# Keys' context of an attention in two parts, and a selective scan with one instruction per state: a two-layer megakernel on one Trainium2 core

## The chip, the cores and the metric

The kernel runs on 1 core of one Trainium2 chip. The metric is the device time of one execution in microseconds, lower is better. Before the change: 777.52 us, the median of 3 runs (776.18 to 780.73). The profiled execution took 777.78 us, with a span of 776.0 us from the first to the last instruction.

## What is computed

Two blocks of an adaptively normed transformer act on 2048 tokens of width 128. Each block takes a layer norm with shift and scale, an attention-like part, a gated addition to x, another norm, and a mixture of experts with a gated addition.

```
# block 0, attention part: a selective scan, 256 channels, 16 states each
u, res = split(x @ W_in + b_in);  u = silu(conv3(u) + conv_b)
dt, Bm, Cm = split(u @ W_x);      delta = softplus(dt @ W_dt + b_dt);  A = -exp(A_log)
h_t = exp(delta_t * A) * h_(t-1) + delta_t * B_t * u_t      # for each channel d and state n
y_t = sum over n of h_t * C_t;    out = (y * silu(res)) @ W_out + b_out
# block 1, attention part: linear attention with random features, 16 heads of 64, 32 features
dd = (64 ** -0.25 * q) @ P.T;     diag = sum(q * q) / 2 / 8
qp = ratio * (exp(dd - diag - max over m of dd) + 1e-4)      # queries: maximum of each token and head
kp = ratio * (exp(dd - diag - max of all dd) + 1e-4)         # keys: ONE maximum over tokens, heads, features
ctx = kp.T @ v;  D_inv = 1 / (qp @ sum of kp over tokens);   out = (qp @ ctx * D_inv) @ Wo + bo
# both blocks: mixture of 8 experts, the best 2 for each token, silu(x W1) * (x W3) @ W2
```

## The kernel before

Tokens lie along the free axis, 4 chunks (NC) of 512 (CH), each of 4 tiles of 128; NT is 16 tiles. Each stage is one Block: every engine has its own instruction stream in it, semaphores order them, and at the block's end all engines meet at a barrier. The stages: constants and modulation, first layer norm (`layernorm`), `scan_inputs`, `scan`, experts 0 (`moe`), whose block also holds the features of block 1's attention (`front`, as its tail), `attention`, and experts 1 (`moe`). All orders are written out by hand; there is no planner.

**Semaphores.** `clear` emits, on GpSimd, the clearing of the semaphores of past stages and frees their numbers. It is called between two blocks: ahead of the experts 0 (in `moe`) and ahead of attention's block.

**The scan** (`scan`). For each chunk c and state n, over two halves j of the channels (HV = 2, 128 partitions each): ScalarE writes exp(delta * A) into PSUM (L1220, one instruction a half; a ring of RA = 2 states, 4 banks). VectorE makes the input term u * B (L1293), reading B from a PSUM bank into which TensorE has spread it over all partitions (L1119). For five states (POOL_N = 4, 6, 9, 11, 14) GpSimd makes the term (L1256), three states ahead. VectorE runs the scan along the tokens (L1307, one instruction a half), starting from the last column of the chunk before. GpSimd multiplies the states by C (L1268), which SP has loaded (L1102, ring of 4), and TensorE adds the products up in PSUM, four states later (L1127). The input term of state n + 1 stands between the two halves of scan n. There is one bank for the spread B, so the spread of the next term waits for the term before. In TensorE's order each n has: spread, sums of y of n - 4, and at n = 4, 8 and 12 the projection, the centring and the variance of the chunk before. In VectorE's order the gate of y (L1281) of the chunk before follows scan 1, the addition to x follows scan 6.

**The features** (`front`). For each tile k, TensorE projects k and q with split weights (L70 to L72) and makes the features; ScalarE squares (L1546) and takes exponentials of the tile before (L1552, L1554); GpSimd folds the squares (L1595); VectorE sums, takes maxima and subtracts (L1612 to L1628). The key features `fk` are taken with the maximum of each token, whose negative is kept in `kneg_t`. `hx` holds the tokens of h in rows (L1568).

**Attention** (`attention`). VectorE finds the least of `kneg_t` over all tokens, through a turn and a spread on TensorE (L1747, L1835, L1837). ScalarE makes the weight of each token `kw` (L1914) and scales all 16 tiles of `hx` with it (L1917); TensorE sums hx.T @ fk over the tiles (L1841), while VectorE sums the weighted `fk` (L1765). Then, in TensorE's order, the column sums (L1845), the context (L1849) out of `gt`, and the product with Wo (L1856); ScalarE makes `gt` and `ksum` out of PSUM. VectorE then weighs the queries with `ksum` (L1784) and the tiles go through turns, projection, norm and rows (`RowsOut`). SP stores the rows for the gathers of the experts 1 and, at the end of its stream, waits for these stores (L1737), as their buffer belongs to the block.

## Time and profile before

| | us |
|---|---|
| median of 3 runs | 777.52 |
| profiled execution | 777.78 |
| its span | 776.0 |
| VectorE busy | 512.2 (66%) |
| TensorE matmuls busy | 563.3 (73%) |
| ScalarE busy | 350.2 (45%) |
| GpSimd busy | 424.1 (55%) |

Times in the rows are microseconds from the span's start, unless marked ns. PE is TensorE's matmuls, PEld its weight loads, DVE VectorE, ACT ScalarE, POOL GpSimd, SP SyncE; a "q" behind the name is the engine's instruction queue. L1307 is line 1307 of the kernel. A row of a timeline has start, time, engine, line, operation, what it writes and reads, shapes and count, and in brackets how long its engine sat idle before it and who ended that. PEclk is TensorE's granted clock, as a share of full speed (1.00 is 2.4 GHz, 0.50 is 1.2 GHz). Shares of busy time are means over stages with different limits; a stage is read by its own rows.

### The profile page before, as it was taken

What the parts mean: (1) busy time and instruction counts of PE and PEld (TensorE: products, weight loads), DVE (VectorE), ACT (ScalarE), POOL (GpSimd) and SP (SyncE); (2) the same over time, 40 slices, a digit from 0 to 9 for tenths busy, and PEclk for the clock granted to TensorE, in tenths of its full rate; (3) what the DMA queues carried; (4) which work ended last, traced back from release to release, by engine and by line L of the source; (5) the groups of instructions that cost most, each with busy time, mean ns of one, the idle gap of its engine ahead of it and who ended that gap; (6) DMA issues with size and microseconds to landing.
All of it is one profiled execution on the core that took longest, in us unless ns stands there. A gap on an engine that the chain in (4) does not pass through costs nothing. (4 is left out here: it accounts for less than half of the span.)

```text
span 776.0 us, 8207 instructions
## 1 busy us (share of the span) xinstructions
PE 563.3 (73%) x2334; PEld 356.7 (46%) x2334; DVE 512.2 (66%) x802; ACT 350.2 (45%) x610; POOL 424.1 (55%) x341
## 2 busy tenths in 40 slices
PE   6681587776777785189899779999578815777774
PEld 4230132322222233166677657777247614656664
DVE  3575999999999993734434437889849555333331
ACT  4677644353453433134444226778533622343330
POOL 1062799898997991147777415567000003776670
PEclk9895689999999997589999989999699965999998
DMA  4000756334445313911111220000500000111115
GB/s 125 3 8 4 136 113 117 100 90 112 105 103 112 98 54 101 341 39 45 49 49 56 72 68 1 1 0 1 163 0 1 28 27 21 47 54 44 46 50 171
DMA packets 43978, 53.44 MB, mean 69 GB/s; under 512 B 6304, under 2 KB 28896, under 8 KB 43552
## 3 DMA queue, kind: packets, MB, share of 16 engines
...
q14 instruction: 21, 0.17, 0.1%
...
## 5 line engine op out<-in xcount | busy, mean ns | idle before, releaser
L1127 PE MATMUL PS<-prod,ident 128*128 128x512 f32 x256 | 136.1, 662 | 34.2 <-POOL prod L1268 29.7
L1268 POOL TENSOR_TENSOR prod<-st,cs 128x1024 f32<-128x1024 f32 x64 | 149.2, 2360 | 17.5 <-DVE st L1307 17.5
L1307 DVE TENSOR_TENSOR_SCAN st<-PS,st,db 128x512 f32<-128x512 f32 x128 | 156.0, 1275 | 0.0
L1220 ACT ACTIVATE PS<-delta,a_neg 128x512 f32<-128x512 f32 x128 | 88.0, 690 | 108.6 <-DVE st L1307 108.6
L558 POOL DMA_INDIRECT xb_f<-h_rows_f,src_f x78 | 75.7, 971 | 56.9 <-DVE src_f L658 33.8
L462 PE MATMUL PS<-expert_w,xt_f 128*128 x312 | 104.5, 460 | 0.1
L566 POOL DMA_INDIRECT y_rows_f<-ob_f,dest_f x78 | 77.5, 994 | 49.3 <-DVE ob_f L686 31.6
L1127 PEld LDWEIGHTS PS<-prod,ident 128*128 128x128 f32 x256 | 50.1, 206 | 97.9 <-POOL prod L1268 49.4
L681 DVE TENSOR_TENSOR hid_f<-sg_f,PS 128x352 f32<-128x352 f32 (+1 forms) x78 | 36.8, 471 | 71.2 <-PE PS L462 50.9
L521 ACT ACTIVATE sg_f<-PS 128x352 f32<-128x352 f32 (+1 forms) x78 | 33.0, 424 | 102.0 <-PE PS L462 102.0
L1595 POOL TENSOR_TENSOR half<-sq 128x512 f32<-128x512 f32 x32 | 41.3, 1295 | 52.7 <-ACT sq L1546 51.6
L462 PEld LDWEIGHTS PS<-expert_w,xt_f 128*128 128x128 f32 x312 | 57.1, 204 | 15.2 <-issue 1.6
L479 PE MATMUL PS<-expert_w,hidt_f 128*128 x390 | 57.9, 280 | 1.6 <-DVE ob_f L686 1.6
L455 PE MATMUL PS<-ident,xb_f 128*128 128x128 f32 x78 | 25.6, 328 | 43.0 <-DMA xb_f<-h_rows_f,src_f 34.6
L1293 DVE TENSOR_TENSOR db<-u,PS 128x1024 f32<-128x1024 f32 x44 | 53.0, 1205 | 0.0
L479 PEld LDWEIGHTS PS<-expert_w,hidt_f 128*128 128x128 f32 x390 | 51.0, 196 | 2.3 <-issue 2.3
L546 POOL MEMSET cum_f<- 128x1 f32 x2 | 0.2, 98 | 94.6 <-POOLq L1670 77.2
L674 DVE COPY xt_f<-PS 128x128 f32<-128x128 f32 x78 | 22.5, 288 | 40.2 <-PE PS L455 39.6
L528 ACT ACTIVATE hidt_f<-PS 128x384 f32<-128x384 f32 (+1 forms) x78 | 34.1, 437 | 31.0 <-PE PS L470 31.0
L1256 POOL TENSOR_TENSOR db<-u,bb 128x1024 f32<-128x1024 f32 x20 | 47.3, 2363 | 0.0
L1119 PE MATMUL PS<-bc_split,sel 96*128 96x512 bf16 x44 | 18.4, 419 | 36.8 <-DVE db L1293 22.2
L1546 ACT ACTIVATE sq<-PS 128x1024 f32<-128x1024 f32 x32 | 32.8, 1025 | 25.1 <-PE PS L72 24.9
...
## 6 DMA issues: line engine op xcount, KB each, us to landing
...
xb_f<-h_rows_f,src_f POOLq DMA_INDIRECT x78, 2.5
```

Of the source, the lines that this page charges most:

```text
L462: pe.matmul(bank(GU_BANK + b % RH * 2 + j)[:, 0:width], xt[:, b % RT, :], w[:, ds(expert[b], width)], start=True, stop=True).then_inc(done, 1)
L479: mm = pe.matmul(bank(OUT_BANK)[:, 0:P], hidt[:, b % RH, k * P:(k + 1) * P], w2[:, ds(expert[b] + k * P, P)], start=(k == 0), stop=(k == K ...
L558: pool.indirect_dma_start(xb[:, b % RX, :], None, h_rows, bass.IndirectOffsetOnAxis(ap=src[:, b:b + 1], axis=0)).then_inc(gathered[b % RX] ...
L566: pool.indirect_dma_start(y_rows, bass.IndirectOffsetOnAxis(ap=dest[:, b:b + 1], axis=0), ob[:, b, :], None).then_inc(scattered, 16)
L681: dve.tensor_tensor(hid[:, b % RH, 0:width], sg[:, b % RH, :], bank(GU_BANK + b % RH * 2 + 1)[:, 0:width], ALU.mult).then_inc(hid_ready, 1)
L1127: mm = pe.matmul(bank(Y_BANK + j), ident[:], prod[:, n % RP, j, :], start=(n == 0), stop=(n == NS - 1))
L1220: act.activation(bank(DA_BANK + (n % RA) * HV + j), delta[:, j, c * CH:(c + 1) * CH], ACT.Exp, scale=a_neg[:, j, n:n + 1]).then_inc(da_rea ...
L1256: pool.tensor_tensor(db[:, n % RB], u[:, :, c * CH:(c + 1) * CH], bb[:, g % RBB, :].unsqueeze(1).broadcast_to([P, HV, CH]), ALU.mult).then ...
L1268: pool.tensor_tensor(prod[:, n % RP], st[:, n], cs[:, n % RC, :].unsqueeze(1).broadcast_to([P, HV, CH]), ALU.mult).then_inc(prod_ready, 1)
L1293: dve.tensor_tensor(db[:, n % RB], u[:, :, c * CH:(c + 1) * CH], bank(B_BANK).unsqueeze(1).broadcast_to([P, HV, CH]), ALU.mult).then_inc(d ...
L1307: dve.tensor_tensor_scan(st[:, n, j, :], bank(DA_BANK + (n % RA) * HV + j), db[:, n % RB, j, :], initial=st[:, n, j, CH - 1:CH], op0=ALU.m ...
L1595: pool.tensor_tensor(half[:, s], sq[:, s, :, 0:DH // 2], sq[:, s, :, DH // 2:DH], ALU.add).then_inc(half_ready[s], 1)
```

## The change

- The scan: one instruction for both halves of a state, 1024 columns in a row. The first column's factor of the second half is 0 (cleared once in PSUM; ScalarE writes from the second column on), and ScalarE adds the carried state, times its factor, to the first column of that half's input term (`carry`). The input term n + 1 now stands ahead of scan n.
- The clears of semaphores move into GpSimd's streams of the blocks, and the first layer norm's semaphores are cleared in `scan_inputs`.
- The rows of attention lie in a buffer that outlives its block; SP does not wait for their stores at the block's end.
- The keys' context: tiles 0 to 11 get a maximum of their own (`kma`), found during the features; ScalarE scales their `hx` and TensorE sums them behind the features, still in the experts' block. In attention only tiles 12 to 15 are scaled and summed; the first part is brought to the common maximum by one factor (`gta`) and added by VectorE, which makes `gt` between its sums of k. The context's products stand ahead of the column sums.

```diff
@@ -391,8 +391,6 @@
                     tail_parts = tail(ctx, y_rows, diag, diag_ready)
-                if used_up:
-                    clear(used_up)
                 in_block_ctx = ExitStack()
@@ -550,6 +548,8 @@
                         before["pool"](pool)
+                    if used_up:
+                        clear(used_up)
                     pool.wait_ge(src_ready, 1)
@@ -831,9 +831,12 @@
+        first_norm_at = len(live)
         layernorm("a0", 0, 0, 1, loads=small_loads[3:],
                               dve_end=scan_constants))
+        first_norm = live[first_norm_at:]
@@ -970,6 +973,7 @@
                     pool.memset(ur[:, :, 0:KW - 1], 0.0).then_inc(pad_ready, 1)
+                    clear(first_norm)
                     pool.sem_inc(split_step, 4)
@@ -1082,7 +1090,7 @@
-                    return (c * NS + n + 1) * HV
+                    return c * NS + n + 1
@@ -1191,6 +1199,24 @@
+                    def first_factors(c):
+                        act.activation(first[:, c % 2, :], a_neg[:, 1, :], ACT.Exp,
+                                       scale=delta[:, 1, c * CH:c * CH + 1]).then_inc(first_ready, 1)
+                    def carry(c, n):
+                        if n in DVE_N:
+                            act.wait_ge(db_dve, c * NDN + (DVE_N.index(n) + 2))
+                        else:
+                            act.wait_ge(db_pool, c * NPN + (POOL_N.index(n) + 1))
+                        act.wait_ge(first_ready, c)
+                        term = db[:, n % RB, 1, 0:1]
+                        act.activation(term, st[:, n, 1, CH - 1:CH], ACT.Identity, bias=term,
+                                       scale=first[:, c % 2, n:n + 1]).then_inc(carried, 1)
+                    act.wait_ge(da_zero, 1)
                     def take_centre(c):
@@ -1214,12 +1240,18 @@
                         for n in range(NS):
+                            if c > 0 or n >= RA:
+                                act.wait_ge(st_ready, scanned(c, n - RA))
                             for j in range(HV):
-                                if c > 0 or n >= RA:
-                                    act.wait_ge(st_ready, scanned(c, n - RA) - HV + (j + 1))
-                                act.activation(bank(DA_BANK + (n % RA) * HV + j),
-                                               delta[:, j, c * CH:(c + 1) * CH], ACT.Exp,
+                                act.activation(bank(DA_BANK + (n % RA) * HV + j)[:, j:],
+                                               delta[:, j, c * CH + j:(c + 1) * CH], ACT.Exp,
                                                scale=a_neg[:, j, n:n + 1]).then_inc(da_ready, 1)
+                            if c > 0:
+                                carry(c, n)
+                            if n == NS - 2 and c + 1 < NC:
+                                first_factors(c + 1)
                             if c == 0 and n == BIAS_AT:
@@ -1275,6 +1307,8 @@
+                    dve.memset(PS[:, DA_BANK * CH:(DA_BANK + RA * HV) * CH]
+                               .rearrange("p (r j t) -> p r j t", j=HV, t=CH)[:, :, 1, 0:1], 0.0).then_inc(da_zero, 1)
@@ -1302,15 +1336,18 @@
                                 dve.wait_ge(prod_ready, (c - 1) * NS + (n + 1))
-                            for j in range(HV):
-                                dve.wait_ge(da_ready, (c * NS + n) * HV + (j + 1))
-                                dve.tensor_tensor_scan(st[:, n, j, :], bank(DA_BANK + (n % RA) * HV + j),
-                                                       db[:, n % RB, j, :], initial=st[:, n, j, CH - 1:CH],
-                                                       op0=ALU.mult, op1=ALU.add).then_inc(st_ready, 1)
-                                if j == 0 and n + 1 in DVE_N:
-                                    input_term(c, n + 1)
-                                if j == 0 and n == NS - 1 and not last:
-                                    input_term(c + 1, 0)
+                            if n + 1 in DVE_N:
+                                input_term(c, n + 1)
+                            if n == NS - 1 and not last:
+                                input_term(c + 1, 0)
+                            dve.wait_ge(da_ready, (c * NS + n + 1) * HV)
+                            if c > 0:
+                                dve.wait_ge(carried, (c - 1) * NS + n + 1)
+                            dve.tensor_tensor_scan(st[:, n].rearrange("p j t -> p (j t)"),
+                                                   bank(DA_BANK + (n % RA) * HV, HV),
+                                                   db[:, n % RB].rearrange("p j t -> p (j t)"),
+                                                   initial=st[:, n, 0, CH - 1:CH],
+                                                   op0=ALU.mult, op1=ALU.add).then_inc(st_ready, 1)
                             if n == YG_AT and follows:
@@ -1532,9 +1576,23 @@
                             features_of(c, t, s)
+                        k = c * TPC + t
+                        if k == PART_A + 1:
+                            pe.wait_ge(hx_ready, NC)
+                            pe.wait_ge(part_max, 1)
+                            pe.transpose(bank(X_BANK)[0:1, 0:P], kma[:, 0:1], ident[:]).then_inc(part_max, 1)
+                        if k == PART_A + 2:
+                            pe.wait_ge(part_max, 3)
+                            pe.matmul(bank(X_BANK)[:, P:P + 1], ones[0:1, :], kma[0:1, 1:2],
+                                      start=True, stop=True).then_inc(part_max, 1)
                         if t == 3 and c + 2 < NC:
                             norm.mean(pe, c + 2)
+                pe.wait_ge(sq_ready[0], NT)
+                for t in range(PART_A):
+                    pe.wait_ge(hxa_ready, t + 1)
+                    pe.matmul(bank(PR[0]), hx[:, t, :], fk[:, t, :], start=(t == 0), stop=(t == PART_A - 1))
@@ -1569,6 +1627,14 @@
                             exponentials(k - 1)
+                        if k == NT - 1:
+                            act.wait_ge(part_max, 5)
+                            act.activation(kwa[:, 0:PART_A], kneg_t[:, 0:PART_A], ACT.Exp, bias=kma[:, 2:3],
+                                           scale=-1.0).then_inc(kwa_ready, 1)
+                            act.wait_ge(kwa_ready, 1)
+                            for i in range(PART_A):
+                                act.activation(hx[:, i, :], hx[:, i, :], ACT.Copy,
+                                               scale=kwa[:, i:i + 1]).then_inc(hxa_ready, 1)
                         if t == 1 and c + 1 < NC:
@@ -1654,6 +1720,18 @@
                         tile(c * TPC + t)
+                        k = c * TPC + t
+                        if k == PART_A - 1:
+                            dve.wait_ge(k_max, PART_A)
+                            dve.tensor_reduce(kma[:, 0:1], kneg_t[:, 0:PART_A], axis=AX.X,
+                                              op=ALU.min).then_inc(part_max, 1)
+                        if k == PART_A + 1:
+                            dve.wait_ge(part_max, 2)
+                            dve.tensor_reduce(kma[0:1, 1:2], bank(X_BANK)[0:1, 0:P], axis=AX.X,
+                                              op=ALU.min).then_inc(part_max, 1)
+                        if k == PART_A + 2:
+                            dve.wait_ge(part_max, 4)
+                            dve.tensor_copy(kma[:, 2:3], bank(X_BANK)[:, P:P + 1]).then_inc(part_max, 1)
                         if t == 1 and c + 1 < NC:
@@ -1711,12 +1794,11 @@
-                KM_BANK, GT_BANK, KS_BANK, CTX_BANK, CWO_BANK = 0, 1, 2, 3, 4
+                KM_BANK, GT_BANK, KS_BANK, CTX_BANK, CWO_BANK = 0, 5, 2, 3, 4
-                                   lambda c: ROWS_BANK if c < NC - 1 else Q_BANK)
-                clear(used_up)
+                                   lambda c: ROWS_BANK if c < NC - 1 else Q_BANK, rows=rows_sb[:])
@@ -1733,14 +1815,13 @@
-                    for done in out_rows.rows_stored:
-                        sp.wait_ge(done, 16)
+                    clear(used_up)
@@ -1764,6 +1846,12 @@
                                                      ALU.mult, ALU.add).then_inc(kacc_step, 1)
+                        if t == GT_AT:
+                            dve.wait_ge(gt_psum, 1)
+                            dve.wait_ge(gta_ready, 1)
+                            dve.tensor_tensor(gt[:], bank(GT_BANK), gta[:], ALU.add).then_inc(gt_sum, 1)
+                            dve.wait_ge(gt_sum, 1)
+                            dve.tensor_scalar(gt[:], gt[:], RATIO, hsum[:, 2:3], ALU.mult, ALU.add).then_inc(gt_ready, 1)
                     dve.wait_ge(ctxt_zero, 1)
@@ -1836,20 +1924,20 @@
                               start=True, stop=True).then_inc(km_b, 1)
-                    for t in range(NT):
-                        pe.wait_ge(hxw_ready, t + 1)
-                        mm = pe.matmul(bank(GT_BANK), hx[:, t, :], fk[:, t, :], start=(t == 0), stop=(t == NT - 1))
+                    for t in range(PART_A, NT):
+                        pe.wait_ge(hxw_ready, t - PART_A + 1)
+                        mm = pe.matmul(bank(GT_BANK), hx[:, t, :], fk[:, t, :], start=(t == PART_A), stop=(t == NT - 1))
                     mm.then_inc(gt_psum, 1)
-                    pe.wait_ge(kacc_step, NT)
-                    for i in range(2):
-                        mm = pe.matmul(bank(KS_BANK), ones[:], kacc[:, i, :], start=(i == 0), stop=(i == 1))
-                    mm.then_inc(ks_psum, 1)
                     pe.wait_ge(gt_ready, 1)
                     mm.then_inc(ctx_psum, 1)
+                    pe.wait_ge(kacc_step, NT)
+                    for i in range(2):
+                        mm = pe.matmul(bank(KS_BANK), ones[:], kacc[:, i, :], start=(i == 0), stop=(i == 1))
+                    mm.then_inc(ks_psum, 1)
                     pe.wait_ge(ctxt_ready, 4)
@@ -1913,16 +2001,16 @@
                     act.wait_ge(kw_ready, 1)
-                    for t in range(NT):
+                    for t in range(PART_A, NT):
                         act.activation(hx[:, t, :], hx[:, t, :], ACT.Copy, scale=kw[:, t:t + 1]).then_inc(hxw_ready, 1)
+                    act.activation(km[:, 3:4], kma[:, 2:3], ACT.Exp, bias=km[:, 2:3], scale=-1.0).then_inc(fa_ready, 1)
+                    act.wait_ge(fa_ready, 1)
+                    act.activation(gta[:], bank(A_BANK), ACT.Copy, scale=km[:, 3:4]).then_inc(gta_ready, 1)
                     act.wait_ge(consts_ready, 2)
                         act.activation(q, q, ACT.Identity, bias=eps_q[:, 0:1]).then_inc(fq_ready, 1)
-                    act.wait_ge(gt_psum, 1)
-                    act.wait_ge(hsum_ready, 1)
-                    act.activation(gt[:], bank(GT_BANK), ACT.Identity, bias=hsum[:, 2:3],
-                                   scale=RATIO).then_inc(gt_ready, 1)
                     act.wait_ge(ks_psum, 1)
```

## Rows read from the trace of the kernel before

**Rows 1.** VectorE's waits between 78 and 290 us: who for whom, total, times, longest.

```profile
DVE yg L1281 <- PE PS L1127: 3.0, 3, 1.0
```

**Rows 2.** The page's groups, scans and input terms: count, busy us, mean ns, idle before.

```profile
L1307 DVE TENSOR_TENSOR_SCAN st<-PS,st,db 128x512 f32<-128x512 f32 x128 | 156.0, 1275 | 0.0
L1293 DVE TENSOR_TENSOR db<-u,PS 128x1024 f32<-128x1024 f32 x44 | 53.0, 1205 | 0.0
```

**Rows 3.** VectorE's timeline around a chunk's seam.

```profile
130.07 1.22 DVE L1293 TENSOR_TENSOR db<-u,PS 128x1024 f32<-128x1024 f32 x1
131.18 2.47 DVE L1307 TENSOR_TENSOR_SCAN st<-PS,st,db 128x512 f32<-128x512 f32 x2
133.55 1.22 DVE L1293 TENSOR_TENSOR db<-u,PS 128x1024 f32<-128x1024 f32 x1
...
136.97 1.23 DVE L1281 TENSOR_TENSOR yg<-PS,rg 128x1024 f32<-128x1024 f32 x1 [1.01 <-PE PS L1127]
```

**Rows 4.** Busy in PE, PEld, DVE, ACT, POOL; PEclk; DMA: last chunk from n = 2.

```profile
247.70:289.20 41.50, 33.46 (x68) 12.19 (x66) 41.50 (x35) 17.85 (x27) 41.50 (x18) 0.92 0.30 84
```

**Rows 5.** GpSimd's timeline: the product of n = 2.

```profile
141.77 2.35 POOL L1268 TENSOR_TENSOR prod<-st,cs 128x1024 f32<-128x1024 f32 x1 [2.25 <-DVE st L1307]
```

**Rows 6.** TensorE's timeline around n = 12 of chunk 1.

```profile
164.95 2.86 PE L1127 MATMUL PS<-prod,ident 128*128 128x512 f32 x4 [2.38 <-POOL prod L1268]
...
169.32 0.39 PE L1119 MATMUL PS<-bc_split,sel 96*128 96x512 bf16 x1
```

**Rows 7.** Timeline of the scan's start.

```profile
77.59 1.21 DVE L1293 TENSOR_TENSOR db<-u,PS 128x1024 f32<-128x1024 f32 x1
...
78.86 0.61 PE L1119 MATMUL PS<-bc_split,sel 96*128 96x512 bf16 x1 [1.47 <-DVE db L1293]
...
82.51 2.35 POOL L1268 TENSOR_TENSOR prod<-st,cs 128x1024 f32<-128x1024 f32 x1 [5.16 <-DVE st L1307]
```

**Rows 8.** Timeline of the features' last two tiles.

```profile
537.54 0.39 PE L72 MATMUL PS<-wqp_high,hs_low 128*128 128x512 f32 x1
...
537.75 0.69 DVE L1628 TENSOR_TENSOR fq<-PS,mq 128x512 f32<-128x512 f32 x1
...
540.51 2.64 POOL L1595 TENSOR_TENSOR half<-sq 128x512 f32<-128x512 f32 x2 [1.45 <-ACT sq L1546]
...
541.66 0.40 PE L72 MATMUL PS<-wqp_high,hs_low 128*128 128x512 f32 x1
...
542.60 0.63 ACT L1554 ACTIVATE fq<-fq 128x512 f32<-128x512 f32 x1 [0.19 <-DVE fq L1628]
```

**Rows 9.** Timeline of attention's start.

```profile
549.89 0.17 DVE L1747 TENSOR_REDUCE km<-kneg_t 128x1 f32<-128x16 f32 x1 [3.41 <-PEq L708]
...
552.94 4.78 ACT L1917 ACTIVATE hx<-hx,kw 128x128 f32<-128x128 f32 x16
...
553.39 16.50 PE L1841 MATMUL PS<-fk,hx 128*128 128x512 f32 x32 [1.38 <-ACT hx L1917]
553.74 9.36 DVE L1765 SCALAR_TENSOR_TENSOR kacc<-fk,kw,kacc 128x512 f32<-128x512 f32 x14
...
569.73 1.88 PE L1845 MATMUL PS<-kacc,ones 128*128 128x512 f32 x4
...
574.49 1.23 DVE L1784 TENSOR_TENSOR qk<-fq,ksum 128x1024 f32<-128x1024 f32 x1
```

**Rows 10.** Two stretches of the context's sum, columns as in rows 4.

```profile
553.30:558.40 5.10, 5.01 (x6) 2.19 (x7) 5.10 (x10) 5.10 (x17) 0.00 (x0) 0.50 1.03 373
558.40:563.00 4.60, 4.60 (x12) 2.04 (x11) 4.60 (x8) 4.60 (x3) 0.00 (x0) 0.99 0.46 110
```

**Rows 11.** SP's waits.

```profile
SPq L113 <- POOL expert_w L1367: 3.0, 1, 3.0
...
SPq L1737 <- DMA h_rows_f<-rows_f: 1.7, 1, 1.7
```

**Rows 12.** Timeline: the first operation of experts 1.

```profile
628.78 0.29 DVE L590 TENSOR_TENSOR lg<-lg,rb 128x128 f32<-128x128 f32 x1 [5.78 <-PEq L1670]
```

19 lines of the change are left out of this document (18 added, 1 removed).

## The prediction

> **What bounds the kernel now.** I read the page first, then the waits of the scan stage, then the timelines of the places that the diff touches. The stages stand one behind the other, so each is read by itself.
>
> The scan stage (77.6 to 289.2 us) is the longest. Between 78 and 290 us VectorE has one wait in all, three times 1.0 us for the sums of y [rows 1]; otherwise it runs without a hole. So VectorE sets this stage, by its 128 scans (1275 ns each) and 44 input terms (1205 ns) [rows 2]. What each costs is seen from start to start: an input term at 130.07, two scans from 131.18, the next term at 133.55, so 1.11 us for a term and 2.37 / 2 = 1.185 us for a scan [rows 3]. GpSimd is close behind. In the last chunk it is busy 41.50 of 41.50 us with 18 products and terms, 2.31 us each [rows 4]; in every later chunk it waits for VectorE just before that, 2.25 us at n = 2 [rows 5].
>
> The experts' stages keep their work. Behind the features, the keys' context is a stretch in a row: TensorE ends its features at 542.06 [rows 8], the next block begins at 549.89, TensorE sums hx against fk from 553.39 to 569.89, and only at 574.49 can VectorE weigh the queries [rows 9]. What the block waits for is a barrier; GpSimd's last operation ended at 543.15 [rows 8], so up to 6.7 us lie behind it. At the end of attention SP waits 1.7 us for the store of the last rows ahead of the barrier [rows 11].
>
> **The scan: what is removed.** 128 scans of 512 become 64 of 1024 (the factor at the seam is 0, and ScalarE puts the carried state into the term there). The work for an element stays; what goes is one instruction's fixed part, 64 times. A scan of 512 takes about as long as an input term of 1024 [rows 2], so I count two cycles of 0.96 GHz for an element (an estimate): 1.067 us for 512, and 1.185 - 1.067 = 0.118 is the fixed part. A scan of 1024 then takes 2.25 us, and a chunk of 16 gives back 16 x 0.118 = 1.9 us. Bounds: nothing, if the fixed part grew with the length, and 64 x 0.118 = 7.6 us.
>
> The Trainium skill, VectorE: DVE Perf Modes, section The TRN2 errata, gives an instruction that reads PSUM 120 cycles of fixed cost. By it a merged pair saves 0.125 us and the stage 8.0 us, where the rows make it 7.6; I stay with the rows.
>
> **The order in the scan.** Before, the input term n + 1 stood between the two halves of scan n; now it stands ahead of scan n. This helps at the chunk's seam. The gate waits for y of the last chunk, which TensorE adds behind the spread that follows term 2; it starts at 136.97, 3.42 us behind the start of term 2 at 133.55, with 1.01 us of wait [rows 3]. Term and whole scan now fill 1.11 + 2.25 = 3.36 of this, so the wait goes to 0.1: 0.9 us in each of three chunks.
>
> It also hurts. Each term must find its spread ready 1.18 us earlier than now, and TensorE does the spreads in order between the sums of y, which follow GpSimd. The tight place is n = 12: sums at 164.95 (2.86 us, behind a wait of 2.38 for GpSimd), the variance, and then the spread at 169.32, done at 169.71 [rows 6]. Counted from product 2 (141.77 [rows 5]) that is 27.9 us, and GpSimd's pace, which sets it, stays. VectorE in the new order wants it at 26.4: nine scans (3 to 11) x 2.25, the terms 5, 7, 8, 10 and 12 x 1.11, the addition to x 0.65. So up to 1.5 us of new wait, and little where TensorE's clock is high there (the sums take 1.9 us then). I take 1.0 in each of chunks 1 and 2 and 0.4 in chunk 0.
>
> **Start and end of the scan.** The first product waits for scan 0. Term 0 starts at 77.59, its end frees the spread of term 1 (78.86, 0.61 us), so term 1 comes at 79.6 and scan 0 at 80.7 to 83.0; GpSimd starts at 82.51 now [rows 7]: 0.5 us lost. The cell cleared for the seam lies beside ScalarE's table load. In the last chunk GpSimd is busy all through [rows 4], so from n = 2 on it sets the end, and what VectorE gains there is lost.
>
> ScalarE gets one small operation for each scan. Its two exponentials (0.63 to 0.71 each for 512 [rows 8]) start when scan n - 2 ends; with the carry they are done some 1.8 us later. VectorE comes to scan n after at least one term and one scan, 3.36 us. That cover is 1.5 us; without it each scan would wait for the carry.
>
> Sum up to n = 2 of the last chunk: three chunks x (1.9 + 0.9) = 8.4, less 0.5, less 2.4 of new waits: **5.5 us**, bounds 2.5 and 8.
>
> **Rows on chip.** rows_sb outlives the block, so SP no longer waits for the last store. Its 1.7 us [rows 11] go in front of the routing, which VectorE starts at 628.78 after 5.78 us of idling at the barrier [rows 12] and runs one step behind the other; late next is ScalarE's last copy, which the store itself follows. GpSimd still waits for the store ahead of its gathers, behind the routing. **Gain 1.7 us**, bounds 1.3 and 1.8.
>
> **Clearing aside.** The clears leave GpSimd's way into the blocks. Ahead of the experts the zeroing of the weights' tail, and with it SP's third weight load, can start earlier (SP waits 3.0 us for it [rows 11]); those loads are followed by the attention's on the same engines, so the gathers behind them hardly gain. In attention GpSimd has only constants to write. Their new places are ahead of long waits of GpSimd. I take 0, bounds 0 and -0.7.
>
> **Context in two parts.** In the features' loop VectorE gets three small operations (0.6 us, an estimate) and TensorE two with waits. At the end of k = 14 TensorE must wait for VectorE's minimum behind tile 13: that tile ends at 538.44, with the new operations about 538.9, while TensorE starts its last matmul of features 14 at 537.54 and goes on 0.23 later [rows 8]. With the turn at k = 13 TensorE comes about 1.5 us late: its features end at 543.6, not 542.06. ScalarE's exponentials of tile 14 end at 543.23 [rows 8], then 544.6; with that of the weights TensorE starts at 545.3. Part A is 12 tiles, 24 of the 32 matmuls. The 32 took 16.50 us [rows 9]: the first six 5.1 us at the low level, 0.85 each, the other 26 0.44 each (granted 0.50 and 0.99 [rows 10]). At the high level part A takes 10.5 us and ends at 555.8. ScalarE's scalings (4.78 / 16 = 0.30 each [rows 9]) keep ahead. The barrier then waits for TensorE; GpSimd, with the same 6.7 us behind its last operation, would be there at 551.4. So the block starts at 556.1, **6.2 us later** than 549.89.
>
> From the start S: weights at S + 3.05 as now. Part B is 8 matmuls, 3.5 to 6.8 us, from S + 3.5. VectorE's third sum of k starts at S + 3.85 and each takes 0.67 (9.36 / 14) [rows 9]: ten are done at S + 9.2; then the two operations on gt (1.3) and six more sums (4.0): S + 14.5. Then the column sums 1.88 [rows 9] and ksum (0.7), with hand-overs: weighing at S + 17.3, against S + 24.6 now. The products for the context lie beside. That is 7.3 us less, so 1.1 gained at the high level. But TensorE now works in short pieces: 1.7 us idle before part A, then 3.5, 3.5 and 2. Behind the hole from 542.06 its clock was at the low level and stayed there from 553.3 to 558.4 while it worked [rows 10]. At that level the column sums take 1.8 us more, part B holds VectorE up by up to 1.4, and four matmuls of part A cost 1.6. Of these 4.8 I take 1.4. **The part costs 0.3 us**, bounds -1.1 and +4.
>
> The Trainium skill, TensorE: Matmul & The Clock Gate, section HAM oscillation, says that TensorE in bursts with idle stretches between them falls back to half clock and starts each burst cold. By it the column sums and part B run low, and the part would cost about 2 us; in full it is rival C.
>
> **Sum.** -5.5 - 1.7 + 0.3 = -6.9 us from the profiled execution's 777.78 (span 776.0 and 1.8 around it): 770.9. The median of the runs is 0.3 below that execution, so **770.6 us**.
>
> **Rivals.**
> A, no new waits in the scan and a warm TensorE: -7.9 - 1.7 - 1.1 = -10.7, 766.8 us. For it: the spread at n = 12 misses only where the sums ran slow. Chance 0.2.
> B, TensorE's order takes the scan's gain: the full wait at n = 12 and one again for the first term of the next chunk; a gain of 2 us, and attention costs 1.5: 777.5 - 2 - 1.7 + 1.5 = 775.3. For it: GpSimd leaves the order little room [rows 4, 5]. Chance 0.22.
> C, slower: the clock stays low through the context. Part A takes 24 x 0.85 = 20.4, 9.9 more; with part B's 1.4 and the column sums' 1.8 the part costs -1.1 + 13.1 = 12.0; less 7.2 for the rest, 782.3 us. It decides from 13 of the 24 matmuls of part A at the low level, where the whole comes to nothing. Against it: in this very sum the clock came back within 5.1 us of steady work [rows 10], and the hole ahead of part A is 1.7 us, not 11. Chance 0.05.
> D, the merged scan saves nothing, its time going with the elements alone: 770.6 + 3 x 1.9 = 776.3. For it no row; the input term shows that 1024 elements out of one instruction are no dearer than 512 elements of a scan. Chance 0.06.
>
> **Numbers.** Forecast (768.5 to 773.5) 0.47, A 0.2, B 0.22, D 0.06, C 0.05. The range that holds 8 in 10 is 765.5 to 776.5. Under 0.5% (3.9 us) a change of this kernel can't be told from none: faster by more takes the forecast, A and a little of B, 0.70; within it 0.25; slower 0.05.
>
> **What would show it.** Right: 64 scans 2.2 to 2.3 us from start to start; VectorE's waits for the gate gone, and new ones for the spread at term 13; GpSimd's last product about 5.5 us earlier; the routing 1.7 us earlier against the last copy of rows; attention's block starting 6 us later against GpSimd's last operation of the features, and the weighing 17 to 19 us behind its start. Wrong: scans over 2.35 us; scans that wait for the carry; part A that ends over 13 us behind its start; VectorE's sums going down in the scan with the stage not following.

## The result and the profile after

The changed kernel took 774.33 us, median of 12 runs (769.85 to 776.62), against 777.49 (773.23 to 783.37) for the kernel before in its 12 runs beside it: a ratio of 0.9935, interval 0.991 to 0.996 (the ratio compares the runs of the two kernels and is not the quotient of the two medians, which is 0.9959). The same kernel run again in a later group (e9 below) came to 775.46 against 778.01, ratio 0.9959, interval 0.9929 to 0.9988. The medians differ by 3.2 and 2.6 us, the ratios say 5.1 and 3.2. So the change gives some 2.5 to 5 us, under 1%, where the forecast was 6.9: faster, by about half of what was worked out. Both medians lie in the range of 765.5 to 776.5, and above the forecast's own band of 768.5 to 773.5.

The profiled execution took 775.43 us with a span of 773.6 (before 777.78 and 776.0). I read the two traces by stages that can be cut at the same instruction in every kernel of this case:

| stage | from, to | before | after |
|---|---|---|---|
| scan | VectorE's `centre_w` to SP's first load of expert weights | 228.59 | 225.40 |
| features | subtraction of `fk` for tile 0 to that for tile 15 | 78.87 | 80.85 |
| seam | from there to VectorE's first operation of attention | 6.22 | 11.52 |
| context | from there to the first weighing of the queries (`qk`) | 24.60 | 18.96 |
| projection | from there to the last centred product (`xc_f`) | 47.83 | 47.47 |
| rows | from there to the routing's first operation (`lg`) | 6.46 | 4.80 |
| all else | the rest of the span | 383.43 | 384.60 |

The scan gave 3.2 us, the rows 1.7, and the context in two parts cost 1.98 + 5.30 - 5.64 - 0.36 = 1.3. That is 3.6 less, and the rest of the kernel, which the change leaves all but as it was, took 1.2 more in this execution.

**The scan.** VectorE's groups of the scan stage after (columns: count, busy us, mean ns, idle before), which answer to [rows 2]:

```profile
L1346 DVE TENSOR_TENSOR_SCAN st<-PS,st,db 128x1024 f32<-128x1024 f32 x64 | 147.9, 2338 | 0.0
L1327 DVE TENSOR_TENSOR db<-u,PS 128x1024 f32<-128x1024 f32 x44 | 52.9, 1202 | 5.2 <-PE PS L1127 5.2
```

Its idle places in the timeline, all there are between 78 and 286 us, for [rows 1]:

```profile
79.72 0.28 DVE L1361 TENSOR_TENSOR centre_w<-ident,mean_w 128x128 f32<-128x128 f32 x1 [1.20 <-PEq L853]
81.91 1.22 DVE L1327 TENSOR_TENSOR db<-u,PS 128x1024 f32<-128x1024 f32 x1 [0.78 <-PE PS L1127]
128.19 1.22 DVE L1327 TENSOR_TENSOR db<-u,PS 128x1024 f32<-128x1024 f32 x1 [1.18 <-PE PS L1127]
171.13 1.22 DVE L1327 TENSOR_TENSOR db<-u,PS 128x1024 f32<-128x1024 f32 x1 [1.66 <-PE PS L1127]
222.97 1.22 DVE L1327 TENSOR_TENSOR db<-u,PS 128x1024 f32<-128x1024 f32 x1 [1.59 <-PE PS L1127]
```

64 scans have come for 128, and no scan waits for its carry. The waits for the gate have gone, and four for the spread have come: one at the start, one for term 0 of chunk 1 (128.19), and one for term 13 in chunks 1 and 2. What one costs from start to start is read from the timeline:

```profile
89.80 4.59 DVE L1346 TENSOR_TENSOR_SCAN st<-PS,st,db 128x1024 f32<-128x1024 f32 x2
94.30 1.20 DVE L1327 TENSOR_TENSOR db<-u,PS 128x1024 f32<-128x1024 f32 x1
95.41 4.58 DVE L1346 TENSOR_TENSOR_SCAN st<-PS,st,db 128x1024 f32<-128x1024 f32 x2
```

Two scans take 4.50 us (94.30 - 89.80), so 2.25 each, where two halves took 2.37 [rows 3]. TensorE's timeline shows who is late at n = 12 of chunk 2, as in [rows 6]:

```profile
218.16 3.60 PE L1135 MATMUL PS<-prod,ident 128*128 128x512 f32 x4 [2.40 <-POOL prod L1300]
221.60 1.02 PE L1157 MATMUL PS<-delta,mean_w 128*128 128x512 f32 x2
222.46 0.38 PE L1127 MATMUL PS<-bc_split,sel 96*128 96x512 bf16 x1
```

The sums of y begin when GpSimd's product is there and take 3.60 us at a low clock; behind them come the variance and only then the spread, whose end at 222.84 releases VectorE's term at 222.97.

**The context.** TensorE's, ScalarE's and VectorE's timelines from the features' end on, which answer to [rows 8, 9]:

```profile
541.18 0.38 PE L1587 MATMUL PS<-kma,ones 1*128 1x1 f32 x2 [0.69 <-DVE kma L1730]
...
545.55 0.40 PE L72 MATMUL PS<-wqp_high,hs_low 128*128 128x512 f32 x1
547.57 10.54 PE L1595 MATMUL PS<-fk,hx 128*128 128x512 f32 x24 [1.62 <-ACT hx L1636]
...
558.40 0.17 DVE L1828 TENSOR_REDUCE km<-kneg_t 128x1 f32<-128x16 f32 x1 [8.71 <-PEq L708]
...
561.90 5.40 PE L1929 MATMUL PS<-fk,hx 128*128 128x512 f32 x8 [1.58 <-ACT hx L2005]
568.74 4.06 DVE L1847 SCALAR_TENSOR_TENSOR kacc<-fk,kw,kacc 128x512 f32<-128x512 f32 x6
572.85 3.75 PE L1939 MATMUL PS<-kacc,ones 128*128 128x512 f32 x4 [0.93 <-DVE kacc L1847]
...
577.36 1.23 DVE L1872 TENSOR_TENSOR qk<-fq,ksum 128x1024 f32<-128x1024 f32 x1 [3.63 <-ACT ksum L2015]
```

Part A (the first 12 tiles) takes the 10.5 us forecast, at the high clock, and the block starts 10.8 behind its first matmul, as worked out. Behind the start S the key sum is done at S + 14.4 (14.5 forecast); the column sums then take 3.75 us instead of 1.88, because TensorE's clock is low (columns as in [rows 4]; PEclk is the third number from the end):

```profile
569.00:573.00 4.00, 3.07 (x17) 2.88 (x17) 4.00 (x8) 2.20 (x2) 0.00 (x0) 0.58 0.00 0
573.00:577.00 4.00, 4.00 (x10) 1.93 (x11) 0.69 (x3) 0.36 (x1) 0.00 (x0) 0.57 0.00 0
```

The Trainium skill, TensorE: Matmul & The Clock Gate, section HAM oscillation, has TensorE start each burst cold when it works in bursts with idle stretches between them. The trace agrees for these sums, 3.75 us at 0.57 to 0.58, and not for part A, which ran at 1.00 behind a hole of 1.6 us.

**The rows.** VectorE's timeline at the seam to experts 1, for [rows 12], where the idling was 5.78 us:

```profile
624.83 0.69 DVE L251 TENSOR_TENSOR xc_f<-xc_f,sq_f 128x512 f32<-128x512 f32 x1 [2.74 <-ACT sq_f L246]
629.63 0.29 DVE L590 TENSOR_TENSOR lg<-lg,rb 128x128 f32<-128x128 f32 x1 [4.11 <-PEq L1748]
```

### The profile page after: what moved, and what is told of

It is laid out like the page before. It is cut to its first block and busy times, and to the rows that moved or that the text cites. A ratio compares the mean times of both kernels' runs of the same rounds, so it can differ in the third digit from the quotient of the medians.

```text
span 773.6 us, 8305 instructions
## 1 busy us (share of the span) xinstructions
PE 566.0 (73%) x2337; PEld 356.0 (46%) x2337; DVE 509.5 (66%) x744; ACT 362.5 (47%) x663; POOL 424.6 (55%) x341
## 5 line engine op out<-in xcount | busy, mean ns | idle before, releaser
L1135 PE MATMUL PS<-prod,ident 128*128 128x512 f32 x256 | 134.0, 654 | 39.3 <-POOL prod L1300 34.4
L1346 DVE TENSOR_TENSOR_SCAN st<-PS,st,db 128x1024 f32<-128x1024 f32 x64 | 147.9, 2338 | 0.0
L1248 ACT ACTIVATE PS<-delta,a_neg 128x512 f32<-128x512 f32 (+1 forms) x128 | 83.1, 681 | 85.1 <-DVE st L1346 84.9
L460 PEld LDWEIGHTS PS<-expert_w,xt_f 128*128 128x128 f32 x312 | 56.6, 202 | 14.9 <-issue 1.6
L686 DVE COPY ob_f<-PS 128x128 f32<-128x128 f32 x78 | 22.8, 292 | 27.9 <-PE PS L477 27.9
```

The lines of the kernel that those rows point to most:

```text
L460: pe.matmul(bank(GU_BANK + b % RH * 2 + j)[:, 0:width], xt[:, b % RT, :], w[:, ds(expert[b], width)], start=True, stop=True).then_inc(done, 1)
L1135: mm = pe.matmul(bank(Y_BANK + j), ident[:], prod[:, n % RP, j, :], start=(n == 0), stop=(n == NS - 1))
L1248: act.activation(bank(DA_BANK + (n % RA) * HV + j)[:, j:], delta[:, j, c * CH + j:(c + 1) * CH], ACT.Exp, scale=a_neg[:, j, n:n + 1]).then ...
L1346: dve.tensor_tensor_scan(st[:, n].rearrange("p j t -> p (j t)"), bank(DA_BANK + (n % RA) * HV, HV), db[:, n % RB].rearrange("p j t -> p (j ...
```

## The experiments

Twelve kernels ran, in three groups of four, each group on one chip. The same stages in all of them, with the times (ratios are to the kernel before in the same group):

| kernel | scan | features | seam | context | projection | rows | all else | median us | ratio (interval) |
|---|---|---|---|---|---|---|---|---|---|
| before | 228.59 | 78.87 | 6.22 | 24.60 | 47.83 | 6.46 | 383.43 | 777.5 | |
| after | 225.40 | 80.85 | 11.52 | 18.96 | 47.47 | 4.80 | 384.60 | 774.3 | 0.9935 (0.991 to 0.996) |
| e1 | 225.79 | 78.87 | 6.22 | 24.43 | 47.83 | 6.47 | 386.69 | 776.0 | 0.9982 (0.9953 to 1.0011) |
| e2 | 228.55 | 80.84 | 11.52 | 18.99 | 47.47 | 6.75 | 385.28 | 779.5 | 1.0009 (0.999 to 1.0028) |
| e3 | 223.24 | 78.84 | 6.22 | 24.57 | 47.89 | 4.61 | 382.33 | 774.0 | 0.9935 (0.991 to 0.9959) |
| e4 | 225.75 | 80.85 | 11.52 | 18.99 | 47.46 | 4.68 | 387.15 | 775.4 | 0.9935 (0.9911 to 0.9958) |
| e5 | 223.37 | 80.85 | 11.53 | 18.99 | 47.47 | 4.60 | 384.49 | 771.9 | 0.9882 (0.9853 to 0.9912) |
| e6 | 223.36 | 80.85 | 11.53 | 18.98 | 47.47 | 4.65 | 382.26 | 769.3 | 0.9853 (0.982 to 0.9886) |
| e7 | 223.61 | 80.37 | 8.09 | 18.17 | 47.47 | 4.65 | 379.74 | 766.6 | 0.9838 (0.9806 to 0.987) |
| e8 | 228.58 | 78.88 | 6.22 | 24.52 | 47.80 | 4.60 | 382.60 | 775.3 | 0.9913 (0.9879 to 0.9948) |
| e9 | 223.18 | 80.83 | 11.53 | 18.98 | 47.47 | 4.60 | 381.41 | 775.5 | 0.9959 (0.9929 to 0.9988) |
| e10 | 223.62 | 80.25 | 11.10 | 19.91 | 47.46 | 4.60 | 382.26 | 770.9 | 0.9914 (0.9883 to 0.9944) |
| e11 | 222.17 | 80.25 | 7.67 | 19.20 | 47.47 | 4.60 | 386.14 | 768.6 | 0.9876 (0.9838 to 0.9913) |
| e12 | 222.08 | 80.28 | 6.21 | 21.56 | 47.47 | 4.87 | 387.83 | 768.3 | 0.9871 (0.983 to 0.9913) |

What the table shows first: features, seam, context and projection come back within 0.2 us, mostly within 0.05, in kernels with the same code there, so a difference of half a microsecond is seen in a single trace. The rows' stage varies by 0.3, the scan's by more (e9 tells why), and the last three columns are another matter. "All else" is nearly the same code in all of them and lies between 379.7 and 387.8 us. The intervals of the ratios are 2 to 3 us to either side. So the traces tell what a part costs, and the medians don't.

In the expectations, two marks of the scan stage are used. The 206.4 and 209.5 of e1 go to the start of the last product; 202 to 203.5 in e4 was meant by it as well. The 197.5 of e5 and e6 (and the 192 to 194 expected there) go to the start of the last run of products in the timeline, 9.2 us before. By the first mark the kernels after, e1 and e3 to e7 have 206.4, 206.3, 204.2, 206.7, 204.3, 203.9 and 204.6, and e9 to e12 have 204.1, 204.6, 202.6 and 203.0; the kernel before, e2 and e8 have 209.5. The "experts' first operation" in e9's expectation is GpSimd's; in the kernels with the old scan the clears held it 0.77 us behind SP's load, hence 229.3 there for the table's 228.6.

**e1, the scan alone.** The edit is the scan's part of the change, nothing else of it.

> The kernel before with the one-instruction scan and its carry alone; norm rows through DRAM, clearing and context as before. In the profiled execution of the changed kernel the scan's stage, from centre_w to the start of the last product, took 206.4 us against 209.5. Theory (T): the merged scan's gain is halved by the waits for the spread (5.2, 4 of them), so this kernel saves 3.1 us, ratio 0.996, and its profile shows the stage at 206.4 +- 0.5 with waits of 1.2, 1.6 and 1.6 us at the input term. Rival (V): the stage gains the 5.5 us of the forecast and the profiled execution was a poor draw; then the ratio is 0.993 and the stage is at 204. Rival (C): the rest of the change is what gains; then this is within 0.5 us of before, ratio 0.999 to 1.001.

Measured: 206.3 us, and waits of 6.5 us for the spread in five places; rows, features and context as before. T's stage is met to 0.1. The time is 0.2% less, with T's 0.996 inside the interval, V's 0.993 outside. C is out by the trace, which has the stage 3.2 us shorter. On this run alone V was out too; e3 and e9, with the stage at 204.2 and 204.1, brought its figure back. The wait of 1.48 us lies in the last chunk, where GpSimd's products set the end: e1 has the same 206.3 as the changed kernel (206.4), which lacks it.

**e2, the context in two parts alone.**

> The kernel before with the context in two parts alone; scan, norm rows and clearing as before. In the profiled pair the stretch from the first transposed block of the front to the routing's first operation was 174.1 us after and 174.5 before, with 1.7 of it the rows on chip: the two parts cost 1.3 us. Theory (T): cost of 1.3 us, 0.5 to 2, ratio 1.001 to 1.003, with TensorE's part A ending behind GpSimd's queue and the block starting about 7 us later after the last feature than before. Rival (F), the forecast's +0.3: ratio 1.000. Rival (G): the two parts gain, since the profiled execution lost to a low clock in 570 to 574: -2 us, ratio 0.997.

Measured: features 80.84, seam 11.52, context 18.99, projection 47.47, all within 0.03 of the changed kernel, so 1.97 + 5.30 - 5.61 - 0.36 = 1.3 us slower, and the ratio is 1.0009. T holds by the stages; F and G are out by them, since each of these stages repeats. The timed ratio alone could not tell T from F.

**e3, all but the two parts.**

> The changed kernel with the context summed in one part, behind the block's start, as before; one-instruction scan, rows on chip and clearing aside kept. Theory (T): scan -3.1, rows -1.7, clearing -0.3, together -5.1 against the kernel before, ratio 0.9935 less 0.0015 = 0.992 to 0.993; faster than the changed kernel by 1.3 us. Rival (F): the two parts cost 0.3 and this equals the changed kernel, 0.9935. Rival (G): the two parts gain 2 us and this is at 0.996.

Measured: the timed ratio equals the changed kernel's, as F says, and can't tell F from T. The trace shows the four stages of the context back at the values of before, 1.3 us less than in the changed kernel, so F and G are out by it. It also shows what nobody had asked for: the scan, the same code as in the changed kernel, took 223.24 us for 225.40.

**e4, the sums of y later against the spreads.**

```diff
-                LAG, AHEAD = 4, 3
+                LAG, AHEAD = 5, 3
-                CENTRE_AT, COPY_AT, SQUARE_AT, VAR_AT, LOG_AT, POWER_AT = 8, 9, 10, 12, 13, 15
+                CENTRE_AT, COPY_AT, SQUARE_AT, VAR_AT, LOG_AT, POWER_AT = 8, 9, 10, 13, 14, 15
```

> The changed kernel with TensorE's sums of y one tile of n later against its spreads (LAG 5 for 4), the variance behind the spread of n = 13 (VAR_AT 13 for 12) and the logarithm one n later (14 for 13): the same instructions, in an order that puts no waiting sum or variance ahead of the spreads of n = 13 and n = 0. Theory (T): the waits for the spread at 128.19, 171.13 and 222.97 (1.18, 1.66, 1.59 us) go, and the time falls by up to 4.4 us, by 3 as the likeliest: ratio 0.989 to 0.991, stage at 202 to 203.5 us. Rival (R): the next thing late takes their place, GpSimd's products, which lie up to 4.5 us behind the scan: the gate of y waits again at n = 1 and the time stays within 1 us of the changed kernel's.

Measured: no gain, 206.7 us. VectorE's waits in this kernel (waiter, who for, total, times, longest):

```profile
DVE yg L1315 <- PE PS L1135: 5.0, 3, 1.7
DVE centre_w L1361 <- PEq L853: 1.2, 1, 1.2
DVE db L1327 <- PE PS L1127: 0.8, 1, 0.8
```

The waits for the spread are gone but for the one at the start, and 5.0 us of waits for the gate stand in their place. R is right: sums of y that come one n later bring the gate's wait back. TensorE's order takes its price at one end or at the other.

**e5, only the variance later** (of that diff, only the line with VAR_AT; LAG stays 4).

> The changed kernel with the variance of the norm behind the spread of n = 13 on TensorE (VAR_AT 13 for 12, the logarithm 14 for 13); the sums of y where they are (LAG 4). In the run with both moved, the waits for the spread went and waits of 1.66 us each at the gate of y came, the stage from centre_w to the last product staying at 197.5 us. Theory (O): any wait that is taken off this seam comes back at the next thing that hangs on TensorE's sums of y; here the two waits of 1.66 and 1.59 at n = 13 go, nothing new comes, since the gate's sums aren't moved, and the stage is at 194 +- 0.5 us (3.2 less): ratio 0.989 to 0.991. Rival (B): VectorE, GpSimd and TensorE are in balance over the chunk, a wait of the same size shows elsewhere and the stage stays at 197 +- 0.5, ratio 0.993.

Measured: the waits for term 13 fell to 0.71 and 0.47 us, that for term 0 of chunk 1 stayed (1.24), and the stage is 2.0 us shorter than in the changed kernel's first trace. Against e9, which has 204.1 without the edit, it is no gain. The difference lies in TensorE's clock. Here it is low ahead of n = 13 of chunks 1 and 2, as in the changed kernel's first trace:

```profile
164.00:168.00 4.00, 3.75 (x6) 1.60 (x7) 3.47 (x3) 2.11 (x4) 4.00 (x3) 0.59 0.28 93
216.00:220.00 4.00, 4.00 (x7) 1.54 (x6) 3.53 (x3) 2.02 (x4) 4.00 (x3) 0.58 0.43 127
```

In e9 it is high there. So this run is compared with that first trace: from one chunk's first scan to the next it has 50.97 and 50.73 us for 51.93 and 51.85, about 1 us less in each of two chunks, 2 of O's 3.2. e9 has 51.29 and 51.32, e11 (with the edit) 50.15 and 50.95. Against that first trace B, an unchanged stage, is out.

**e6, the gate later too** (on top of both lines of e4).

```diff
-                YG_AT, PROJECT_AT, X_AT, BIAS_AT = 1, 4, 6, 4
+                YG_AT, PROJECT_AT, X_AT, BIAS_AT = 2, 5, 6, 4
```

> The kernel with the sums of y one n later and the variance behind the spread of n = 13, and beside it the gate of y behind the scan of n = 2 instead of n = 1 (YG_AT 2) and the projection one n later (PROJECT_AT 5). Theory (O): the three waits of 1.66 us at the gate go and nothing takes their place, as VectorE has 3.4 us of scan and term between the two places: stage at 192.5 to 193.5 us for 197.5, ratio 0.987 to 0.989. Rival (B): the projection, now ahead of nothing but later, or the spread of n = 5 behind it, is late next, and the stage is at 196 to 197.5.

Measured: 203.9 us, 2.8 less than e4, where O wanted 4 to 5 and B 1.5 at most. The gate's waits of 1.66 are gone, and term 7 waits 1.04, 1.01 and 1.00 us for its spread, which now stands behind the projection. Both theories had a part of it, and the stage is hardly shorter than e9's 204.1, which has none of these edits.

**e7, 8 tiles in the first part and 8 in the second.**

```diff
-        PART_A, A_BANK = 12, 1
+        PART_A, A_BANK, TURN_AT = 8, 1, 12
-                GT_AT = 9
+                GT_AT = 13
```

(and TURN_AT for PART_A where the maximum is turned and spread)

> The changed kernel with 8 tiles in the first part of the context and 8 in the second (the maximum is over tiles 0 to 7, its turn still behind tile 12; the second part's result is taken up at 13 of the key sum instead of 9). In the changed kernel TensorE's 12 tiles ended at 555.8 and its end at 558.1 set the block's start, while GpSimd's queue was done at 553.5. Theory (P): the block starts 3.5 to 4.5 us earlier behind the last feature; behind the start 4 tiles more are weighed and summed, 4 x 0.88 = 3.5 us at TensorE's high clock, so it is about even, -1 to +0.5 us against the changed kernel, ratio 0.992 to 0.994. Rival (L): the second part runs at the low clock, as TensorE did in 566 to 577, and 4 tiles cost 7 us: 2.5 to 3.5 us slower than the changed kernel, 0.997. Rival (W): weights and sums of the second part lie beside the key sum of VectorE and cost nothing: 4 us faster, 0.988.

Measured: seam 8.09 for 11.52, context 18.17 for 18.96, features 80.37 for 80.85: 4.7 us less. 0.47 of it lies between tiles 0 and 1 of the features (6.51 us for 6.98), which e11, with the same 8 tiles, does not repeat; the seam and the context give 4.2. W is right, and its reason is in TensorE's and VectorE's timelines (of the expectation, TensorE's 12 tiles ended at 558.1, not at 555.8):

```profile
540.37 7.11 PE L1595 MATMUL PS<-fk,hx 128*128 128x512 f32 x16 [1.61 <-ACT hx L1636]
...
547.77 0.17 DVE L1828 TENSOR_REDUCE km<-kneg_t 128x1 f32<-128x16 f32 x1 [5.28 <-PEq L708]
...
551.27 8.83 PE L1929 MATMUL PS<-fk,hx 128*128 128x512 f32 x16 [1.59 <-ACT hx L2005]
551.69 8.04 DVE L1847 SCALAR_TENSOR_TENSOR kacc<-fk,kw,kacc 128x512 f32<-128x512 f32 x12
561.27 1.41 DVE L1847 SCALAR_TENSOR_TENSOR kacc<-fk,kw,kacc 128x512 f32<-128x512 f32 x2
563.25 1.94 PE L1939 MATMUL PS<-kacc,ones 128*128 128x512 f32 x4
565.94 1.22 DVE L1872 TENSOR_TENSOR qk<-fq,ksum 128x1024 f32<-128x1024 f32 x1 [1.41 <-ACT ksum L2015]
```

The second part (551.27 to 560.10) lies beside VectorE's key sum, which ends at S + 14.9 for all 16 tiles (S + 14.4 with 4 tiles in the second part). And TensorE has its high clock when the column sums come: 1.94 us, against 3.75 with four tiles. e11 has 1.94 too; e12 shows that this can't be counted on.

```profile
561.00:565.00 4.00, 3.59 (x20) 2.65 (x21) 2.66 (x7) 0.74 (x1) 0.00 (x0) 1.00 0.00 0
```

**e8, the rows on chip alone.**

> The kernel before with the norm rows of the attention kept on chip alone (and no wait for their store); clearing, scan and context as before. From the last centred product to the routing's first operation it was 6.46 us before, 4.80 after. Theory (T): 4.8 +- 0.15 here, all of it the rows', ratio 0.998. Rival (K): the clearing put aside has a part in it, as the two other seams got 0.75 us shorter with it; then 5.5 here and ratio 0.999.

Measured, VectorE's timeline:

```profile
624.30 0.69 DVE L251 TENSOR_TENSOR xc_f<-xc_f,sq_f 128x512 f32<-128x512 f32 x1 [2.74 <-ACT sq_f L246]
628.90 0.29 DVE L590 TENSOR_TENSOR lg<-lg,rb 128x128 f32<-128x128 f32 x1 [3.91 <-PEq L1670]
```

4.60 us between them, 0.05 below T's interval: all of the gain is the rows', and K is out. The timed ratio of 0.9913 is far more than 1.9 us can give, and no stage of the trace but "all else" (0.8 less) bears the difference. In this group the kernel before had its highest median, 781.65 against 779.1 and 778.0 in the other two, which lowers the ratios of e5 to e8 alike. Why it was slower there was not found.

**e9, the changed kernel once more.**

> The changed kernel itself once more, on the same chip as the three below. The stretch from centre_w to the experts' first operation was 225.4 us in its profiled execution, 223.3 and 223.6 in two kernels with the same scan (no context in two parts; 8 tiles in the first part), and 229.3 to 229.4 in each of three with the old scan. Theory (D): the new scan's waits hang on where TensorE's clock is low, so this run comes out anywhere in 223.2 to 225.8; the time is at a ratio of 0.991 to 0.994, about 4.5 us less than before. Rival (E): the 225.4 belongs to the kernel with its context in two parts of 12 and 4, and comes again within 0.2. Rival (F): a full gain as forecast, ratio 0.990 or less.

Measured: 223.18 us for the scan's stage, so E is out: the same kernel has 225.40 and 223.18. The timed ratio, 0.9959, is above D's. VectorE's idle places in the three seams, and under them two stretches of its windows, where the changed kernel's longer waits were, both of e9:

```profile
124.60 1.22 DVE L1327 TENSOR_TENSOR db<-u,PS 128x1024 f32<-128x1024 f32 x1 [0.16 <-PE PS L1127]
175.89 1.22 DVE L1327 TENSOR_TENSOR db<-u,PS 128x1024 f32<-128x1024 f32 x1 [0.94 <-PE PS L1127]
227.22 1.22 DVE L1327 TENSOR_TENSOR db<-u,PS 128x1024 f32<-128x1024 f32 x1 [0.99 <-PE PS L1127]
```

```profile
126.00:130.00 4.00, 3.52 (x10) 1.25 (x9) 4.00 (x3) 1.86 (x4) 4.00 (x3) 1.00 0.88 159
168.00:172.00 4.00, 1.58 (x5) 0.40 (x4) 4.00 (x3) 2.29 (x6) 4.00 (x3) 1.00 0.19 66
```

then the same stretches in the first profile of the changed kernel:

```profile
126.00:130.00 4.00, 4.00 (x7) 1.52 (x7) 2.82 (x3) 1.69 (x3) 4.00 (x3) 0.59 0.48 143
168.00:172.00 4.00, 4.00 (x8) 1.59 (x7) 2.34 (x2) 1.30 (x2) 4.00 (x3) 0.72 0.31 104
```

The low clock is in e9 too, but elsewhere. These are its stretches ahead of the three seams:

```profile
122.00:126.00 4.00, 3.61 (x9) 1.47 (x10) 3.84 (x4) 1.85 (x4) 4.00 (x3) 1.00 0.25 87
172.00:176.00 4.00, 4.00 (x6) 1.60 (x7) 3.06 (x3) 2.76 (x6) 4.00 (x2) 0.57 0.40 108
223.00:227.00 4.00, 3.82 (x6) 1.55 (x7) 3.22 (x2) 2.76 (x6) 4.00 (x3) 0.57 0.26 92
```

The wait at a seam is 0.16 us where the clock is 1.00, and 0.94 and 0.99 behind a stretch at 0.57. At n = 12 of chunk 2, TensorE's timeline of e9 has the same three steps as the changed kernel's above:

```profile
213.93 1.98 PE L1135 MATMUL PS<-prod,ident 128*128 128x512 f32 x4 [2.40 <-POOL prod L1300]
215.75 1.02 PE L1157 MATMUL PS<-delta,mean_w 128*128 128x512 f32 x2
216.61 0.38 PE L1127 MATMUL PS<-bc_split,sel 96*128 96x512 bf16 x1
```

The spread starts 2.68 us behind the sums' start, for 4.30 there, and VectorE does not wait for it, where it waited 1.59. So D has the reason: a low stretch costs up to 1.7 us where it falls on the sums of y ahead of n = 13, and 0.8 to 1.1 where it falls ahead of the seam. VectorE idles 0.2 + 0.9 + 1.0 = 2.1 us in one execution and 1.2 + 1.7 + 1.6 = 4.4 in the other. No run set the clock; this rests on the same instructions at the two levels. The kernels with the old scan have 228.59, 228.55 and 228.58, and the same three waits of 1.01 us, though their low stretches lie at other places in the kernel before than in e2 and e8: the old order had that much room.

**e10, the maximum's matmul later.**

```diff
-                        if k == PART_A + 2:
+                        if c * TPC + t == PART_A + 3:      # behind project(c, t, 1)
```

> The changed kernel with TensorE's matmul that spreads the first part's maximum moved from the end of k = 14 to behind the second projection of k = 15. In the changed kernel TensorE waited 0.69 us there, and from tile 0's to tile 15's subtraction of fk the features took 80.85 us (three kernels within 0.01) against 78.87 without the two parts, 0.96 of it between tiles 13 and 14. Theory (S): the wait goes and 0.9 to 1.0 us with it: 79.9 us, ratio 0.001 below the changed kernel's. Rival (Q): VectorE, behind by three operations, sets the pace now and only 0.3 us go: 80.5 us.

Measured: features 80.25, between the two. The wait of 0.69 is gone from TensorE's timeline, and with it 0.6 us of the features and another 0.43 of the seam. The context's stage then gave 0.93 back: its second part took 6.59 us for 5.40 at a clock of 0.50, and the column sums came at S + 15.4 and took 3.78 us. In the trace there is no gain up to the weighing (0.1 us). The timed medians have this kernel 4.6 us below e9, and no stage of its trace shows that (the scan, which the edit does not touch, is 0.4 longer): what lowered them was not found.

**e11, three edits together** (variance later, 8 tiles, late matmul).

> Three edits in one: the variance behind the spread of n = 13, 8 tiles in the first part of the context, and the matmul of the maximum behind the second projection of k = 15. By the stages read so far: 0.5 to 1 us less in the scan, 4.3 us less by 8 tiles (3.45 at the block's start, 0.8 behind it), 0.9 less in the features: 5.5 to 6 us less than the changed kernel on this chip, ratio to before 0.984 to 0.986. Rival: the parts overlap (the block's start is then set by GpSimd's end, which the 0.9 doesn't move as far) and it is 4.5 us.

Measured against e9: scan -1.0, features -0.6, seam -3.9, context +0.2, together 5.2 us, between the two. The medians of the group are 768.55 and 775.46, 6.9 us apart, and 9.5 below the kernel before. The intervals of e11 and e12 lie below e9's and just touch that of the changed kernel's first runs (0.991); those of e6 and e7 lie below both, but in the group whose kernel before was slow.

**e12, the same with 6 and 10 tiles** (PART_A 6, GT_AT 15).

> The same with 6 tiles in the first part and 10 in the second (its result taken up at 15 of the key sum). Theory (M): with 8 tiles the block's start is 1.2 us behind what GpSimd's end allows (7.9 against 6.7 us behind its last operation); 6 tiles take 1.75 us off TensorE and the start comes 1.2 us earlier; the second part then ends with or behind the key sum (10 x 0.88 = 8.8 at S + 3.5 = S + 12.4, key sum at S + 14.5) and costs 0 to 1: between 1.2 less and the same as 8 tiles. Rival (L): the second part comes to the front at the low clock and it is 1 to 3 us slower than 8 tiles.

Measured: the seam is down to 6.21 us, the value of every kernel whose context is in one part, so GpSimd's end sets it and TensorE no longer does; M had this right. But the context takes 2.4 us more than with 8 tiles, and the sum of seam and context is 0.9 us worse, L's lower edge:

```profile
552.85 10.53 PE L1929 MATMUL PS<-fk,hx 128*128 128x512 f32 x20 [1.58 <-ACT hx L2005]
566.53 3.63 PE L1939 MATMUL PS<-kacc,ones 128*128 128x512 f32 x4
```

```profile
553.00:557.00 4.00, 4.00 (x6) 1.75 (x7) 4.00 (x7) 3.97 (x12) 0.00 (x0) 0.59 0.99 379
565.00:569.00 4.00, 4.00 (x19) 2.64 (x18) 0.98 (x4) 0.00 (x0) 0.00 (x0) 0.69 0.00 0
```

The second part begins at the low clock and ends (563.38) 0.75 us behind the key sum (562.63). The column sums take 3.63 us, 1.7 more than with 8 tiles, although 10.5 us of matmuls without a hole lie ahead of them. The medians are the same, 768.3 and 768.6.

## Why the prediction was right and wrong, by its own steps

- **The scan's fixed part, 16 x 0.118 = 1.9 us a chunk: right.** 2.25 us from start to start. Rival D is out. The Trainium skill, VectorE: DVE Perf Modes, section The TRN2 errata, gives 120 cycles of fixed cost to an instruction that reads PSUM, which makes the saving of a pair 0.125 us, an estimate. The trace agrees: 2.37 - 2.25 = 0.12.
- **The gate's wait gone, 0.9 a chunk: right.** None is left up to the last chunk's end.
- **The new waits for the spread, 2.4: the term that was mis-sized.** They measured 4.4 us in the profiled execution and 2.1 in e9. The step took 1.0 at n = 12 with up to 1.5 as its bound; the trace has 1.66 and 1.59, where TensorE's clock had fallen, and one of 1.18 at the chunk's seam, which only rival B had. In e9 the wait at n = 13 isn't there at all, and those of the seam are 0.16, 0.94 and 0.99. All else of the term's sum stands: up to the last product, what the stage gained and what VectorE waited in the first three chunks' terms and seams make 7.4 to 7.6 us together in each of the six executions of this scan (3.15 + 4.43 in the profiled one, 3.23 + 4.28 in e1, 5.33 + 2.11 in e3, 4.96 + 2.61 in e7, 5.38 + 2.09 in e9, 4.95 + 2.53 in e10), where the prediction has 8.4 - 0.5 = 7.9. So the stage gives 3.2 us in the profiled execution and 2.8 in e1, but 5.4, 5.4, 5.0 and 5.0 in e3, e9, e7 and e10: 5.5 is the good end of it, 4.4 the mean of the six. The prediction had the clock's part in it as a remark, "little where TensorE's clock is high there", and made a fixed number of it. Rival A's reason, that the spread misses only where the sums ran slow, is what the traces show at n = 13; its warm TensorE is not.
- **Carry and start: right.** No scan waits for a carry. The start has the wait of 0.78 at 81.91, and the first product comes 0.6 us later than before, for 0.5.
- **Rows on chip, 1.7: right.** 1.66 in the changed kernel, 1.86 alone (e8).
- **Clearing aside, 0: right where it was looked at.** SP's wait for the zeroed tail fell from 3.0 [rows 11] to 2.2 us, and GpSimd's first operations of the experts 0 and of attention lie with, no longer behind, the block's others; but the seam is 6.22 us with the clears in it (e1, e8) and without (e3).
- **The context, +0.3: cost 1.3.** The step that failed is the features' end, 1.5 us late. Counted from the features' own start, TensorE ended them 2.7 us later (545.95, less the 1.23 by which tile 0 came later in this execution, against 542.06). The two small operations of TensorE are sized right: the matmuls behind the turn (536.04) come 0.46 us late and those behind the spread of the maximum (541.49) 1.17, 1.6 together. The other 1.0 us, which the prediction did not count, is spread over the tiles, each a little longer than before, and was not taken apart. All behind it stood: part A 10.5 us, the start 10.8 behind it, the key sum at S + 14.4. The low clock was counted in as 1.4 of 4.8 us; it took 1.9 at the column sums and nothing in part A. The projection came 0.36 us shorter in every kernel with the context in two parts, which nobody forecast and no run explains.
- **The way to 770.6.** The changed stages gave 3.6 us in the profiled execution and 6.0 in e9; 5.5 + 1.7 - 0.3 was forecast. The sum took "all else" as it stood in one trace, and that part alone moved by 1.2 us up between the two profiled executions and 2.0 down in e9. The mean of the scan's six, with the rows' 1.8 and the context's 1.3, makes 4.9, and the timed runs say 2.5 to 5.

Rival B named the mechanism of the loss, the order of TensorE, and its time, 775.3, is nearer to the medians than the forecast's. As a whole it fell as well: the scan keeps 3 to 5 us, not 2. That the medians lie in the forecast's range owes something to its width: the sum was 3.7 and 4.9 us off.
